# Gate and up in three chunks of 512, 352 and 512 columns, and the last half block of the down projection stacked

## The chip, the cores and the metric

The kernel runs on one core of a Trainium2 chip. The metric is device time in microseconds (us), the median of several executions. The core has TensorE (matrix products, into the eight banks of PSUM), VectorE, ScalarE, GpSimd and SyncE, each with a queue of its own; they wait for one another on semaphores.

## The reference

64 sequences of 64 tokens with 256 features go through a gated cross-attention on a context and then through a transformer layer whose weights come in two sets, "v" and "l": a mask picks the set for each token. What the change touches is the end of that layer, a gated MLP with 688 hidden features:

```python
mi = rms_norm(hidden_states, ln_post_attn_w)
v_out = jax.nn.silu(mi @ v_gate) * (mi @ v_up) @ v_down
l_out = jax.nn.silu(mi @ l_gate) * (mi @ l_up) @ l_down
hidden_states = hidden_states + jnp.where(vm, v_out, l_out)
```

## The kernel before

The kernel has two stages. The first runs over 32 pairs of sequences (128 tokens each) and computes all the attentions; it stores the rows to memory sorted by the set of weights that each token needs, and meanwhile splits all MLP weights into a high and a low part (`mlp_hi`, `mlp_lo`), so that a product of full precision is made of three fast ones: high by high, high by low, low by high (`split3`). The second stage runs over 33 tiles of 128 rows, each of one set of weights. Its order is written out by hand, one program for each engine, as a pipeline over tiles.

In the body of tile s TensorE does the following, in this order: the gate and up products of tile s; the transposes of the next tile's rows (`flip_rows`, into bank 6); the down products of the tile before (`down(s - 1)`, into bank 7); the transposes of the hidden features `hid` (six blocks of 128, into banks 4 and 5).

Gate and up have 688 columns each. They are computed in four chunks of 344 columns: bank 0 gets the first half of gate, bank 1 the first half of up, bank 2 the second half of gate, bank 3 the second half of up. Each chunk is six matmuls, for two blocks of the 256 input features. ScalarE takes the silu of a half of gate (into `sg`, line 760), and VectorE multiplies it by the half of up and the row's scale (into `hid`, line 1070). ScalarE also makes the squares for the next tile (line 741), the high part of the transposed rows (line 745) and the high part of the transposed hid (`hhi`, line 765); VectorE makes the low parts (lines 1050 and 1078), weighs the next rows (line 1046) and adds the residual of the tile before (`finish`, line 1056).

Down has a contraction of 688 features, five whole blocks of 128 and a sixth of which 48 rows are in use and the others are zero, so 18 matmuls of 256 columns. GpSimd gathers the rows (line 515), keeps their residual, takes the reciprocal root and scatters the finished rows (line 529).

In the trace, tiles that share memory go by the name of the first: `dense_hi` and `dense_lo` are the high and low parts of the transposed rows (ghi, glo), `qkv_hi` and `qkv_lo` those of the transposed hid (hhi, hlo), `kself` the gathered and weighed rows, `kexp` the silu (sg), `probs` the residual and the finished rows. All the matmuls of `split3` stand at line 1106, all transposes at line 1113.

Of the kernel before, what the change touches and what calls it, by code (L numbers as in the profile page):

```python
# [20 lines left out]
F32 = mybir.dt.float32  # L21
# [3 lines left out]
ALU = mybir.AluOpType  # L25
ACT = mybir.ActivationFunctionType
AX = mybir.AxisListType

P = 128
BATCH, SEQ, D, DC = 64, 64, 256, 128  # L30
TOK = BATCH * SEQ
PAIRS = TOK // P
KT = D // P
# [5 lines left out]
QUART = HQ * SEQ  # L39
FF = 688  # L40
FT = -(-FF // P)
FC = FF // 2
FIRST = 6
TILES = PAIRS + 1
EPS = 1e-6
# [18 lines left out]
def build(nc, a, out):  # L64
    ctx = ExitStack()
    with ctx:
        def sb(name, cols, dt=F32, parts=P):
            return ctx.enter_context(nc.sbuf_tensor(name, [parts, cols], dt))

        def sem(name):  # L70
            return ctx.enter_context(nc.semaphore(name))

        def two(make, name, *args):
            return [make(f"{name}{n}", *args) for n in range(2)]
# [23 lines left out]
        mlp_hi, mlp_lo = sb("mlp_hi", MLP, F32R), sb("mlp_lo", MLP, F32R)  # L98
# [61 lines left out]
        ss3, v3, rstd3 = two(sb, "ss3", 1), sb("v3", 1), two(sb, "rstd3", 1)  # L160
        ghi, glo = dense_hi[:, 0:D], dense_lo[:, 0:D]
        hhi, hlo = qkv_hi[:, 0:FT * P], qkv_lo[:, 0:FT * P]
        hid = sb("hid", FT * P)
# [4 lines left out]
        sg = kexp2[:, 0:FF]  # L168
# [18 lines left out]
        B = [ctx.enter_context(nc.psum_tensor(f"bank{n}", [P, 512], F32)) for n in range(8)]  # L187
# [46 lines left out]
             "idx_loaded", "fetch_done", "gi_copied", "si_copied", "ss3_done", "v3_done", "rstd3_done", "gw_done", "res_done",  # L234
             "gT_ready", "ghi_done", "glo_done", "dn_ready", "o_done"))
        g_loaded, out_stored = two(sem, "g_loaded"), two(sem, "out_stored")
        gu_ready = [sem(f"gu_ready{n}") for n in range(4)]
        sg_done, hid_done, hT_ready, hhi_done, hlo_done = (two(sem, n) for n in (
            "sg_done", "hid_done", "hT_ready", "hhi_done", "hlo_done"))

        def after(eng, s, v):

            if not (isinstance(v, int) and v <= 0):
                eng.wait_ge(s, v)
# [307 lines left out]
        def _(act):  # L552
            sc = nc.scalar
# [146 lines left out]
            def body(do):  # L700
                do(l_of_v, 2)
                do(square_h1, 3)
                do(copy_h1T, 3)
                do(mlp_high, 0)
                do(square_x1, 1)
                do(x_high, 0)
                do(copy_cqT, 3)
                do(exp_self(0), 2)
                do(l_of_k, 1)
                do(exp_self(1), 2)  # L710
                do(exp0, 0)
                do(split_qkv(0), 0)
                do(copy_pT(0), 2)
                do(l_of_q, 1)
                do(split_dense, 1)
                do(copy_pT(1), 2)
                do(exp_cross(0), 3)
                do(context_high, 0)
                do(exp_cross(1), 3)
                do(copy_p2T(0), 3)  # L720
                do(copy_p2T(1), 3)
                do(tanh, 0)
                do(split_qkv(1), 0)
                do(att_high, 2)
                do(square_fused, 0)
                do(copy_qT, 1)
                do(copy_kT, 1)
                do(catt_high, 3)
                do(copy_ckT, 1)
                do(copy_cv, 1)  # L730
                do(x1_high, 0)

            turns(act, body, 4)


            def square_row(s, p):
                act.wait_ge(g_loaded[p], 8 * (s - p) + 16)

                after(act, ss3_done, s)
                after(act, rstd3_done, s - 1)  # L740
                sc.activation(junk[:, :], g[p], ACT.Square, scale=D ** -0.5, accum_out=ss3[p][:, :]).then_inc(ss3_done, 1)

            def high(s):
                act.wait_ge(gT_ready, s + 1)
                sc.activation(ghi[:, :], B[6][:, 0:D], ACT.Copy).then_inc(ghi_done, 1)
# [6 lines left out]
            def body(s, p):  # L752
                last = isinstance(s, int) and s == TILES - 1
                if not last:
                    square_row(s + 1, 1 - p)
                act.wait_ge(rstd3_done, s + 1)
                for n in range(2):
                    act.wait_ge(gu_ready[2 * n], s + 1)
                    after(act, hid_done[n], s)
                    sc.activation(sg[:, n * FC:(n + 1) * FC], B[2 * n][:, 0:FC], ACT.Silu, scale=rstd3[p][:, :]).then_inc(sg_done[n], 1)  # L760
                if not last:
                    high(s + 1)
                for n, (lo, hi) in enumerate(((0, 4), (4, FT))):
                    act.wait_ge(hT_ready[n], s + 1)
                    sc.activation(hhi[:, lo * P:hi * P], B[4 + n][:, 0:(hi - lo) * P], ACT.Copy).then_inc(hhi_done[n], 1)  # L765
# [4 lines left out]
        def _(dve):  # L770
            ve = nc.vector
# [289 lines left out]
            def body(s, p):  # L1061
                last = isinstance(s, int) and s == TILES - 1
                if not last:
                    weigh(s + 1, 1 - p)
                dve.wait_ge(rstd3_done, s + 1)
                for n in range(2):
                    c = slice(n * FC, (n + 1) * FC)
                    dve.wait_ge(sg_done[n], s + 1)
                    dve.wait_ge(gu_ready[2 * n + 1], s + 1)
                    ve.scalar_tensor_tensor(hid[:, c], B[2 * n + 1][:, 0:FC], rstd3[p][:, 0:1], sg[:, c], ALU.mult, ALU.mult).then_inc(hid_done[n], 1)  # L1070
                if not last:
                    low(s + 1)
                if not (isinstance(s, int) and s == 0):
                    finish(s - 1, 1 - p)
                for n, (lo, hi) in enumerate(((0, 4), (4, FT))):
                    dve.wait_ge(hhi_done[n], s + 1)
                    c = slice(lo * P, hi * P)
                    ve.tensor_tensor(hlo[:, c], B[4 + n][:, 0:(hi - lo) * P], hhi[:, c].bitcast(F32), ALU.subtract).then_inc(hlo_done[n], 1)

            tiles(dve, body)  # L1080
            finish(TILES - 1, (TILES - 1) % 2)
# [2 lines left out]
        def _(pe):  # L1084
            te = nc.tensor

            def product(dst, parts, start=True):

                for n, (lhsT, rhs) in enumerate(parts):
                    last = te.matmul(dst, lhsT, rhs, start=start and n == 0, stop=n == len(parts) - 1, skip_group_check=True)  # L1090
                return last
# [6 lines left out]
            def split3(dst, xhi, xlo, whi, wlo, width, k_tiles, col, wait_low, end=True):  # L1098

                n, total = 0, 3 * k_tiles  # L1100
                for xs, ws in ((xhi, (whi, wlo)), (xlo, (whi,))):
                    if xs is xlo:
                        wait_low()
                    for k in range(k_tiles):
                        for w in ws:
                            last = te.matmul(dst, xs[:, k * P:(k + 1) * P], w[:, col(k)], start=n == 0, stop=end and n == total - 1, skip_group_check=True)  # L1106
                            n += 1
                return last
# [268 lines left out]
            def down(s, expert):  # L1377
                for n in range(2):
                    pe.wait_ge(hhi_done[n], s + 1)
                after(pe, o_done, s)  # L1380
                base = expert * DN + 2 * GU

                def wait_low():
                    for n in range(2):
                        pe.wait_ge(hlo_done[n], s + 1)
                split3(B[7][:, 0:D], hhi, hlo, mlp_hi, mlp_lo, D, FT, lambda k: bass.ds(base + k * D, D), wait_low).then_inc(dn_ready, 1)

            def expert_of(s):
                return pe.value_load(is_l[0:1, bass.ds(s, 1)], min_val=0, max_val=1)
# [3 lines left out]
            def body(s, p):  # L1393
                last = isinstance(s, int) and s == TILES - 1
                first = isinstance(s, int) and s == 0
                base = expert_of(s) * GU
                pe.wait_ge(ghi_done, s + 1)
                pe.wait_ge(glo_done, s + 1)
                for n in range(4):

                    after(pe, hid_done[n // 2], s)
                    c = (n % 2) * FF + (n // 2) * FC
                    split3(B[n][:, 0:FC], ghi, glo, mlp_hi, mlp_lo, FC, KT, lambda k: bass.ds(base + k * 2 * FF + c, FC),
                           lambda: None).then_inc(gu_ready[n], 1)
                if not last:
                    flip_rows(s + 1)
                if not first:
                    down(s - 1, expert_of(s - 1))
                for n, (lo, hi) in enumerate(((0, 4), (4, FT))):
                    for m in range(2):  # L1410
                        pe.wait_ge(hid_done[m], s + 1)
                    after(pe, hlo_done[n], s)
                    flip(B[4 + n], hid[:, lo * P:hi * P], hi - lo, hT_ready[n])
# [86 lines left out]
```

## Time and profile before

| | |
|---|---|
| median of 3 runs | 895.5 us (895.07 to 895.63) |
| profiled execution | 894.5 us |
| its span, first to last instruction | 892.7 us |
| mean granted TensorE clock | 0.981 |
| busy: TensorE, VectorE, ScalarE, GpSimd | 92%, 71%, 51%, 56% |

The span is what the trace covers. A granted clock of 1.00 is full speed. The busy shares are averages over both stages. In the trace, PE is TensorE's matmuls, PEld its weight loads, DVE is VectorE, ACT is ScalarE, POOL is GpSimd and SP is SyncE.

### The profile page before, as it was taken

The page shows a single profiled execution, that of the slowest core. Times are in us where ns is not written, and L with a number is a line of the kernel's source. Part 1 is how long each engine was busy: PE and PEld are TensorE (multiplying, and loading weights), DVE is VectorE, ACT ScalarE, POOL GpSimd, SP SyncE. Part 2 cuts the span into 40 slices and gives each one's busy share as a digit, 9 for nine tenths or more (in the row PEclk, how much of TensorE's full clock was granted, in tenths as well). Part 3 has the DMA queues.
Part 4 walks back from the last instruction along what each step waited for, and adds up shares of the span by engine and source line. Part 5 has one row for each costly group of instructions (what it writes and reads, how often), then busy time and mean ns, then how long its engine had stood idle before and what let it go on. Part 6 is the DMA issues. An engine that isn't in the chain of part 4 may idle for free.

```text
span 892.7 us, 23520 instructions
## 1 busy us (share of the span) xinstructions
PE 822.7 (92%) x7263; PEld 679.1 (76%) x7264; DVE 633.2 (71%) x1363; ACT 457.9 (51%) x1269; POOL 499.2 (56%) x1026
## 2 busy tenths in 40 slices
PE   3689999999999999999999999999579999999994
PEld 3457777777777777777777777776469999999994
DVE  3668888888888888888888888887334555445452
ACT  3346665565655656556665566655333344434331
POOL 1445556655566555665556655566146666666652
PEclk9989999999999999999999999999879999999998
DMA  7011111211112111121111211111001111111110
GB/s 219 27 34 47 43 41 42 65 51 41 39 39 65 51 41 39 39 65 51 41 39 39 65 51 41 39 39 32 13 25 38 35 41 37 40 38 39 41 35 17
DMA packets 49981, 40.74 MB, mean 46 GB/s; under 512 B 17728, under 2 KB 47362, under 8 KB 49954
## 3 DMA queue, kind: packets, MB, share of 16 engines
q1 hardware_dynamic: 45730, 31.84, 12.8%
q0 software_dynamic: 4224, 8.56, 3.2%
q8 instruction: 15, 0.25, 0.1%
q14 instruction: 12, 0.10, 0.0%
HBM read 25.14 MB, written 8.55 MB: 38 GB/s over the span
## 4 chain that ended last, share of the span: by engine, by line
PE 71%; DVE 22%; issue 2%; DMA 2%; ACT 1%; SPq 1%; POOL 0%; POOLq 0%; ACTq 0%; DVEq 0%
PE bank L1106 39%; PE bank L1113 13%; DVE x L926 4%; DVE rot L952 4%; PE bank L1240 4%; PE bank L1090 4%; PE bank L1256 4%; PE bank L1304 4%; DVE mx L872 2%; DVE bank L874 2%; DVE l_att L976 2%; DVE qk L937 1%; DVE att L882 1%; PE bank L1237 1%; DVE h L978 1%
## 5 line engine op out<-in xcount | busy, mean ns | idle before, releaser
L463 POOL TENSOR_TENSOR rot<-qk,trig 128x256 f32<-128x256 f32 x64 | 58.7, 937 | 86.9 <-DVE qk L937 86.9
L872 DVE TENSOR_REDUCE mx<-bank 128x8 f32<-128x512 f32 x128 | 87.8, 686 | 8.3 <-PE bank L1240 4.1
L874 DVE TENSOR_TENSOR bank<-bank,mx 128x512 f32<-128x512 f32 x128 | 89.5, 699 | 4.4
L409 POOL TENSOR_TENSOR tick<-nhalf 1x1 f32<-1x1 f32 x261 | 53.7, 206 | 64.9 <-DVE probs L1056 42.1
L1113 PEld LDWEIGHTS bank<-cst,probs 128*128 128x128 f32 x512 | 58.5, 141 | 39.8 <-issue 24.3
L1106 PE MATMUL bank<-mlp_hi,dense_hi 128*128 x264 | 87.5, 334 | 1.3 <-DVE dense_lo L1050 1.1
L481 POOL TENSOR_TENSOR kexp<-ckT,cst 128x1024 f32<-128x1024 f32 x32 | 61.0, 1905 | 44.2 <-PE bank L1304 41.7
L1106 PE MATMUL bank<-qkv_hi,x1hi 128*128 128x512 f32 x192 | 85.6, 446 | 0.0
L1106 PE MATMUL bank<-mlp_lo,dense_hi 128*128 x264 | 84.2, 321 | 0.0
L1113 PE MATMUL bank<-cst,probs 128*128 128x128 f32 x512 | 80.6, 280 | 3.3 <-ACT probs L685 3.0
L417 POOL TENSOR_TENSOR rstd<-v,nhalf 128x1 f32<-128x1 f32 x129 | 72.6, 563 | 10.1
L1106 PE MATMUL bank<-qkv_lo,x1hi 128*128 128x512 f32 x192 | 77.2, 402 | 0.0
L630 ACT ACTIVATE l_part<-bank,scal 128x256 f32<-128x256 f32 x96 | 45.3, 472 | 56.9 <-PE bank L1106 47.0
L1070 DVE SCALAR_TENSOR_TENSOR hid<-bank,rstd,kexp 128x344 f32<-128x344 f32 x66 | 37.8, 573 | 50.8 <-PE bank L1106 50.8
L765 ACT ACTIVATE qkv_hi<-bank 128x512 fp32r<-128x512 f32 x66 | 28.9, 488 | 72.1 <-PE bank L1113 72.1
L1106 PE MATMUL bank<-mlp_hi,dense_lo 128*128 x264 | 63.4, 322 | 0.0
L472 POOL TENSOR_TENSOR kself<-kT,cst 128x1024 f32<-128x1024 f32 x32 | 60.9, 1904 | 2.6 <-ACT kT L585 2.6
L415 POOL TENSOR_TENSOR v<-ss,eps 128x1 f32<-128x1 f32 x129 | 27.3, 212 | 60.2 <-ACT junk L590 53.5
L1106 PE MATMUL bank<-qkv_hi,x1lo 128*128 128x512 f32 x192 | 60.8, 398 | 0.0
L760 ACT ACTIVATE kexp<-bank,rstd 128x344 f32<-128x344 f32 x66 | 35.7, 541 | 42.5 <-PE bank L1106 41.7
L442 POOL TENSOR_TENSOR fused<-gmc,xin 128x256 f32<-128x256 f32 x32 | 23.3, 727 | 56.1 <-DVE gmc L922 56.1
L1106 PE MATMUL bank<-mlp_hi,qkv_hi 128*128 x198 | 51.1, 295 | 0.9 <-ACT qkv_hi L765 0.9
(221 smaller groups left out, 2435.1 us busy)
## 6 DMA issues: line engine op xcount, KB each, us to landing
xcT<-in_xcT SPq DMA_DIRECT2D x32, 192.0 KB, 2.4
vbd<-v_row SPq DMA_DIRECT2D x128, 34.0 KB, 1.9
mlp_raw<-in_mlp_w SPq DMA_DIRECT2D x32, 134.0 KB, 2.4
xin<-in_x SPq DMA_DIRECT2D x32, 128.0 KB
h_rows<-h SPq DMA_DIRECT2D x32, 128.0 KB, 1.8
vbd<-cv_row SPq DMA_DIRECT2D x128, 18.0 KB
cin<-in_ctx SPq DMA_DIRECT2D x32, 64.0 KB
mlp_lo<-in_qkv_w SPq DMA_DIRECT2D x2, 768.0 KB, 7.7
```

What stands on the lines that cost most here:

```text
L409: gp.tensor_tensor(tick[:, n:n + 1], nhalf[0:1, :], nhalf[0:1, :], ALU.add)
L417: gp.tensor_tensor(dst[:, :], v[:, :], nhalf[:, :], ALU.pow).then_inc(done, 1)
L463: gp.tensor_tensor(dst[:, :, lo:lo + HD // 2], src[:, :, hi:hi + HD // 2], trig[:, HD + lo:HD + lo + HD // 2].unsqueeze(1).to_broadcast([P ...
L472: gp.tensor_tensor(kself[:, :].rearrange("p (g h k) -> p g h k", g=4, h=HQ), kT[:, :].rearrange("p (g k) -> p g k", g=4).unsqueeze(2).to_b ...
L481: gp.tensor_tensor(kexp2[:, :].rearrange("p (b h k) -> p b h k", b=2, h=HH), ckT[:, :].rearrange("p (b k) -> p b k", b=2).unsqueeze(2).to_ ...
L630: sc.activation(l_part[:, c * D:(c + 1) * D], B[bank][:, D:2 * D], ACT.Copy, scale=scal[p][:, 1:2]).then_inc(lpart_done[c], 1)
L872: ve.tensor_reduce(ms, s3, AX.X, ALU.max).then_inc(m_done, 1)
L874: ve.tensor_tensor(s3, s3, ms.unsqueeze(2).to_broadcast([P, HH, SEQ]), ALU.subtract).then_inc(done[h], 1)
L926: ve.scalar_tensor_tensor(x1[p][:, :], fused[:, :], rstd0[:, 0:1], normw_bc[:, :], ALU.mult, ALU.mult).then_inc(x1_done, 1)
L1070: ve.scalar_tensor_tensor(hid[:, c], B[2 * n + 1][:, 0:FC], rstd3[p][:, 0:1], sg[:, c], ALU.mult, ALU.mult).then_inc(hid_done[n], 1)
L1106: last = te.matmul(dst, xs[:, k * P:(k + 1) * P], w[:, col(k)], start=n == 0, stop=end and n == total - 1, skip_group_check=True)
L1113: last = te.transpose(dst[:, t * P:(t + 1) * P], src[:, t * P:(t + 1) * P], ident)
```

## The change

Gate and up, which lie beside each other in the weights (1,376 columns), are computed in three chunks. Chunk 0 is 512 columns of gate into bank 0. Chunk 1 is 352 columns into bank 1: the last 176 of gate and the first 176 of up. Chunk 2 is the other 512 columns of up into bank 2. The silu is taken of 512 and of 176 columns, and VectorE's two products have 176 and 512 columns; the first of them waits for the second silu, since its columns of up and that silu share bank 1. Bank 3 isn't used in this stage any more.

In the sixth block of down, the low part of hid is written into partitions 64 to 127 of the high part's block (they were zero), and the host puts a second copy of the 48 rows of weights at rows 64 to 111 of the padded block. Two matmuls, by the high and by the low part of the weights, then do what three did. The product of the low parts, which `split3` leaves out, is thereby added for that block.

```diff
+LAST = (FT - 1) * P
+CHUNK = 512
+MID = 2 * FF - 2 * CHUNK
+OVER = FF - CHUNK
...
-        gu_ready = [sem(f"gu_ready{n}") for n in range(4)]
+        gu_ready = [sem(f"gu_ready{n}") for n in range(3)]
...
-                for n in range(2):
-                    act.wait_ge(gu_ready[2 * n], s + 1)
-                    after(act, hid_done[n], s)
-                    sc.activation(sg[:, n * FC:(n + 1) * FC], B[2 * n][:, 0:FC], ACT.Silu, scale=rstd3[p][:, :]).then_inc(sg_done[n], 1)
+                for n, c in ((0, slice(0, CHUNK)), (1, slice(CHUNK, FF))):
+                    act.wait_ge(gu_ready[n], s + 1)
+                    for m in range(2):
+                        after(act, hid_done[m], s)
+                    sc.activation(sg[:, c], B[n][:, 0:c.stop - c.start], ACT.Silu, scale=rstd3[p][:, :]).then_inc(sg_done[n], 1)
...
-                for n in range(2):
-                    c = slice(n * FC, (n + 1) * FC)
-                    dve.wait_ge(sg_done[n], s + 1)
-                    dve.wait_ge(gu_ready[2 * n + 1], s + 1)
-                    ve.scalar_tensor_tensor(hid[:, c], B[2 * n + 1][:, 0:FC], rstd3[p][:, 0:1], sg[:, c], ALU.mult, ALU.mult).then_inc(hid_done[n], 1)
+                for m in range(2):
+                    dve.wait_ge(sg_done[1], s + 1)
+                    dve.wait_ge(gu_ready[1 + m], s + 1)
+                    c, bank = ((slice(0, OVER), B[1][:, OVER:MID]), (slice(OVER, FF), B[2][:, 0:CHUNK]))[m]
+                    ve.scalar_tensor_tensor(hid[:, c], bank, rstd3[p][:, 0:1], sg[:, c], ALU.mult, ALU.mult).then_inc(hid_done[m], 1)
...
-                    c = slice(lo * P, hi * P)
-                    ve.tensor_tensor(hlo[:, c], B[4 + n][:, 0:(hi - lo) * P], hhi[:, c].bitcast(F32), ALU.subtract).then_inc(hlo_done[n], 1)
+                    c = slice(lo * P, min(hi * P, LAST))
+                    last = ve.tensor_tensor(hlo[:, c], B[4 + n][:, 0:c.stop - c.start], hhi[:, c].bitcast(F32), ALU.subtract)
+                    if n:
+                        c = slice(LAST, LAST + P)
+                        last = ve.tensor_tensor(hhi[P // 2:P, c], B[4 + n][0:P // 2, P:2 * P], hhi[0:P // 2, c].bitcast(F32), ALU.subtract)
+                    last.then_inc(hlo_done[n], 1)
...
-                split3(B[7][:, 0:D], hhi, hlo, mlp_hi, mlp_lo, D, FT, lambda k: bass.ds(base + k * D, D), wait_low).then_inc(dn_ready, 1)
+                split3(B[7][:, 0:D], hhi, hlo, mlp_hi, mlp_lo, D, FT - 1, lambda k: bass.ds(base + k * D, D), wait_low, end=False)
+                product(B[7][:, 0:D], [(hhi[:, LAST:LAST + P], w[:, bass.ds(base + (FT - 1) * D, D)]) for w in (mlp_hi, mlp_lo)],
+                        start=False).then_inc(dn_ready, 1)
...
-                for n in range(4):
-
-                    after(pe, hid_done[n // 2], s)
-                    c = (n % 2) * FF + (n // 2) * FC
-                    split3(B[n][:, 0:FC], ghi, glo, mlp_hi, mlp_lo, FC, KT, lambda k: bass.ds(base + k * 2 * FF + c, FC),
+                for n, c, width in ((0, 0, CHUNK), (1, CHUNK, MID), (2, CHUNK + MID, CHUNK)):
+
+                    after(pe, (sg_done[0], hid_done[0], hid_done[1])[n], s)
+                    split3(B[n][:, 0:width], ghi, glo, mlp_hi, mlp_lo, width, KT, lambda k: bass.ds(base + k * 2 * FF + c, width),
                            lambda: None).then_inc(gu_ready[n], 1)
...
         padded[:FF] = v[f"{L1}{e}_down"]
+        padded[LAST + P // 2:FF + P // 2] = padded[LAST:FF]
```

## Rows read from the trace of the kernel before

**Rows 1.** The page: busy us of each engine (share of the span) and instructions.
```profile
PE 822.7 (92%) x7263; PEld 679.1 (76%) x7264; DVE 633.2 (71%) x1363; ACT 457.9 (51%) x1269; POOL 499.2 (56%) x1026
```
**Rows 2.** One stretch: length, busy PE, PEld, DVE, ACT, POOL, clock, DMA share, GB/s.
```profile
700.00:740.00 40.00, 40.00 (x295) 39.89 (x294) 20.16 (x41) 16.27 (x42) 25.72 (x72) 1.00 0.12 39
```
**Rows 3.** Groups on TensorE, 640 to 893: busy us, mean ns, idle before, releaser.
```profile
L1106 PE MATMUL bank<-mlp_hi,dense_hi 128*128 x264 | 87.5, 334 | 1.3 <-DVE dense_lo L1050 1.1 <-issue 0.2
...
L1106 PE MATMUL bank<-mlp_hi,qkv_hi 128*128 x198 | 51.1, 295 | 0.9 <-ACT qkv_hi L765 0.9
...
L1113 PE MATMUL bank<-cst,hid 128*128 128x128 f32 x198 | 27.1, 273 | 0.6 <-DVE hid L1070 0.6
```
**Rows 4.** Timeline: first load of gate/up, tiles 1 and 32 (start, us, instruction).
```profile
660.60 0.19 PEld L1106 LDWEIGHTS bank<-mlp_hi,dense_hi 128*128 128x128 f32 x1 [0.41 <-issue]
...
871.42 0.19 PEld L1106 LDWEIGHTS bank<-mlp_hi,dense_hi 128*128 128x128 f32 x1
```
**Rows 5.** Timeline of one tile: weight loads at the ends of gate/up and down.
```profile
742.34 0.19 PEld L1106 LDWEIGHTS bank<-mlp_lo,dense_hi 128*128 128x128 f32 x1
...
745.96 0.30 PEld L1113 LDWEIGHTS bank<-cst,kself 128*128 128x128 f32 x2
...
746.33 0.19 PEld L1106 LDWEIGHTS bank<-mlp_lo,qkv_hi 128*128 128x128 f32 x1
...
748.37 0.68 PEld L1113 LDWEIGHTS bank<-cst,hid 128*128 128x128 f32 x6
```
**Rows 6.** Timeline of the first stage: loads for 256 columns, then for 512 (four).
```profile
407.59 0.19 PEld L1106 LDWEIGHTS bank<-wg_lo,xhi 128*128 128x128 f32 x1
...
407.83 0.19 PEld L1106 LDWEIGHTS bank<-wg_lo,xhi 128*128 128x128 f32 x1
...
415.70 0.19 PEld L1106 LDWEIGHTS bank<-qkv_lo,x1hi 128*128 128x128 f32 x1
...
416.40 0.42 PEld L1106 LDWEIGHTS bank<-qkv_hi,x1lo 128*128 128x128 f32 x2
```
**Rows 7.** Timeline of the same tile as rows 5: VectorE.
```profile
741.88 0.42 DVE L1056 TENSOR_TENSOR probs<-bank,probs 128x256 f32<-128x256 f32 x1 [1.31 <-PE bank L1106]
...
743.88 0.72 DVE L1046 TENSOR_TENSOR kself<-kself,wpost_bc 128x256 f32<-128x256 f32 x1
...
746.38 0.57 DVE L1070 SCALAR_TENSOR_TENSOR hid<-bank,rstd,kexp 128x344 f32<-128x344 f32 x1 [1.29 <-PE bank L1106]
```
**Rows 8.** Groups by shape, VectorE and ScalarE: busy us, mean ns, idle before.
```profile
L952 DVE TENSOR_TENSOR rot<-qk,trig 128x512 f32<-128x512 f32 x32 | 39.0, 1220 | 0.0
...
L1070 DVE SCALAR_TENSOR_TENSOR hid<-bank,rstd,kexp 128x344 f32<-128x344 f32 x66 | 37.8, 573 | 50.8 <-PE bank L1106 50.8
L937 DVE SCALAR_TENSOR_TENSOR qk<-bank,scal,l_part 128x256 f32<-128x256 f32 x64 | 30.5, 476 | 0.2
L1078 DVE TENSOR_TENSOR qkv_lo<-bank,qkv_hi 128x512 fp32r<-128x512 f32 x33 | 22.8, 691 | 20.2 <-ACT qkv_hi L765 20.2
...
L1078 DVE TENSOR_TENSOR qkv_lo<-bank,qkv_hi 128x256 fp32r<-128x256 f32 x33 | 13.7, 415 | 0.0
...
L990 DVE TENSOR_TENSOR cattlo<-bank,catthi 128x128 fp32r<-128x128 f32 x32 | 8.9, 278 | 0.9 <-ACT catthi L585 0.9
...
L760 ACT ACTIVATE kexp<-bank,rstd 128x344 f32<-128x344 f32 x66 | 35.7, 541 | 42.5 <-PE bank L1106 41.7 <-issue 0.8
```
**Rows 9.** Timeline of tile 0: the second product and the transposes behind it.
```profile
658.86 0.57 DVE L1070 SCALAR_TENSOR_TENSOR hid<-bank,rstd,kexp 128x344 f32<-128x344 f32 x1 [1.30 <-PE bank L1106]
...
659.58 0.85 PE L1113 MATMUL bank<-cst,hid 128*128 128x128 f32 x6 [0.61 <-DVE hid L1070]
```
**Rows 10.** Timeline of the last tile: VectorE's low parts, the first down matmul's load.
```profile
878.73 1.02 DVE L1078 TENSOR_TENSOR qkv_lo<-bank,qkv_hi 128x512 fp32r<-128x512 f32 x2 [0.64 <-ACT qkv_hi L765]
...
879.18 0.18 PEld L1106 LDWEIGHTS bank<-mlp_hi,qkv_hi 128*128 128x128 f32 x1 [1.14 <-issue]
```
**Rows 11.** Timeline of the same tile as rows 5: GpSimd's gather.
```profile
747.04 1.09 POOL L515 DMA_INDIRECT kself<-h_rows,gi  x1 [0.56 <-issue]
```

More of the change, by code:

```diff
@@ L41 @@
 FT = -(-FF // P)
-FC = FF // 2
+LAST = (FT - 1) * P
+CHUNK = 512
+MID = 2 * FF - 2 * CHUNK
+OVER = FF - CHUNK
 FIRST = 6
```

## The prediction

> **What bounds the kernel now.** I read the page's busy row first, then a stretch of 40 us, then the groups of TensorE instructions in the last stage, and last the order of time inside one tile. The busy row says TensorE 92% [rows 1], an average over two stages. The change touches only the second one, the tiles, from about 650 us on: there, in 40 us, TensorE is busy for all 40, VectorE for 20, ScalarE for 16, GpSimd for 26, at a granted clock of 1.00, that is the 2.4 GHz level [rows 2]. A busy TensorE is not yet a saturated one, so I went to the groups: the gate/up products have 1.3 us of idle time ahead of them in all 33 tiles, the down products 0.9, the transposes of hid 0.6 [rows 3]. So no wait ends last in this stage; what TensorE's own queue costs is what a tile costs. Gate/up of tile 1 begins at 660.60 and of the last tile at 871.42, 31 tiles later: 6.80 us a tile [rows 4].
>
> Matmul durations overlap, so I take prices from start to start. Weight loads keep step with the matmuls one for one and their starts are easy to count. In one tile: load 2 of gate/up at 742.34, load 25 (the first of the row transposes) at 745.96: 3.62 over 23, 0.1574 us for a matmul of 344 columns. Load 2 of down at 746.33, first load of the hid transposes at 748.37: 2.04 over 17, 0.120 us for 256 columns [rows 5]. For 512 columns this stage has no row. The projections of the first stage do, with the same split into high and low parts: 415.70, 415.94, 416.17, 416.40, so 0.70 over 3, 0.2333 us [rows 6].
>
> **The change, step by step.**
>
> *Gate/up.* Before, 4 chunks by 6 matmuls of 344 columns: 24 x 0.1574 = 3.778 us. After, 12 of 512 and 6 of 352, the same 8,256 columns. From 344 to 512 the price rises by 75.9 ns for 168 columns, 0.452 each, so 352 costs 0.161. Sum: 12 x 0.2333 + 6 x 0.161 = 2.800 + 0.966 = 3.766. Six instructions fewer save 0.012 us a tile, nearly nothing, because the three prices are close to proportional to the columns: 0.469, 0.458 and 0.456 ns per column. Bounds for 512: the line through 256 and 344 (0.425 per column) gives 0.2288, a sum of 3.711 and a saving of 0.067; three steps of the projections read with the 10 ns rounding against me (0.71 over 3, 0.2367) and 352 at 0.1615 give 3.809, a loss of 0.031. I take 0.2333: it is a measured row of that width. That its address was fixed, while here a register holds it, is no reason for more: 256-column matmuls of the first stage with fixed addresses begin at 407.59 and, two on, at 407.83, the same 0.12 that down pays with a register [rows 5, 6].
>
> *Down.* Five whole blocks keep 15 matmuls. The sixth, 48 rows of 128 in use, took 3 and takes 2, since the low part stands in partitions 64 to 127 beside a second copy of the weights. One matmul of 256 columns goes: 0.120 us a tile. The duplicate weights fill rows that were zero, so every load and DMA keeps its size.
>
> *Silu and the gating product.* ScalarE now waits for chunk 0 whole (6 x 0.233 = 1.40 us instead of 0.94), and VectorE's first product waits for the second silu. Cover: the second product, now 512 columns, is what the hid transposes wait for. Before it ran from 746.38 to 746.95 and the transposes' first load came at 748.37, 1.42 us later, behind the row transposes and down [rows 5, 7]. After, it starts at the same place behind gate/up. A price for 512: a plain subtraction of that width from a bank takes 0.69; at 256 columns the scalar_tensor_tensor form reads 0.476 against 0.415, so I take 0.75 against the 0.573 of 344. The upper bound is the dearest 512 row, 1.22 (rot) [rows 8]. Down is 0.12 shorter. The cover left is 1.42 - 0.18 - 0.12 = 1.12 us, with 1.22 still 0.65. The 512-column silu (344 columns took 0.541, so 512 at most 0.81 in proportion) is over before chunk 1 ends, 0.97 us behind chunk 0; the silu and the product of 176 (below the 0.541 and 0.573 of 344 [rows 8], together under 1.12) fit inside chunk 2's 1.40. Price 0. Without the cover each 0.1 us would cost 33 x 0.1 = 3.3 us.
>
> *Lower parts.* VectorE's second subtraction (0.415) becomes two of 128 columns, one of them on 64 partitions from 0 into 64: 0.28 each by the 128-column row [rows 8], +0.15 us. No row shows the half with 64 partitions; at the most it costs the 0.415 of 256 columns, +0.28. Queued behind it is the weighing of the next rows (743.88 to 744.60), for which TensorE's row transposes wait, at 745.96 [rows 5, 7]: 1.36 us of cover, 1.08 at that bound. Price 0.
>
> *The ends.* Tile 0 has no down to hide behind: its second product ends at 659.43, and TensorE follows at 659.58 after 0.61 us of idle time [rows 9]. There +0.18 us is paid once (0.12 to 0.65). At the last tile down begins at 879.18, its 12 high matmuls take 12 x 0.12 = 1.44, to 880.62, and VectorE is ready with the low parts at 878.73 + 1.02 = 879.75 [rows 10]: after, 10 high matmuls end 0.24 earlier and VectorE 0.15 to 0.28 later, still over 0.3 us of cover, and the matmul is saved there too. Nothing moves past SP's or GpSimd's queue. GpSimd's loop runs from the finished tile (741.88 + 0.42 = 742.30) over scatter, rows kept and rsqrt to the end of the gather (747.04 + 1.09 = 748.13), 5.83 us of 6.80 [rows 7, 11], a margin of about 1 us.
>
> *Sum.* 33 tiles x (0.120 + 0.012) = 4.36, less 0.18: 4.2 us. The profiled execution took 894.5 (span 892.7), so 890.3 on its own scale; the median of the runs shown is 895.5, 1.0 above it, so I forecast **891.3**, 0.47% less.
>
> **Rivals.** (1) *A fixed price per matmul.* If what lies above the pure column time is paid per instruction, 0.120 - 256/2.4 ns = 13.3 ns each, 512 columns would cost 0.2266 and 352 0.160: 3.679, a saving of 0.099 + 0.120 a tile, 7.2 - 0.2 = 7.0 us, 888.5. The row of 512 speaks against it: 0.2333 is 20 ns above the column time. The Trainium skill's page TensorEngine Tiling (Array Packing), section Instruction Overhead, gives each matmul about 60 cycles of overhead; as an estimate by that, 25 ns at 2.4 GHz, seven fewer would save 0.28 us a tile and the time would be about 886; the gate/up rows, 14 ns above 344/2.4, do not agree. (2) *Another loop paces the tile*: GpSimd's gather and scatter, or the rows' landing, give back what TensorE saves, and the time stays at 895.5. For it: GpSimd is the second busiest here. Against it: it would need a loop of 6.8 us where 5.83 is read. (3) *Slower: the late second product.* VectorE's 512-column product ends behind the down matmuls, and TensorE stands still ahead of the hid transposes in every tile. It costs something from 1.12 us of delay on, and eats the gain at 1.25; at 1.35 the time is 895.5 + 3.3 = 898.8. For it: both silus now stand ahead of both products. Against it: the cover, and 20 us of idle VectorE in 40.
>
> **How the numbers follow.** My forecast has 0.82, rival (1) 0.08, rival (2) 0.06, rival (3) 0.04. About 0.2% (1.8 us) is what a measurement of this kernel can tell from no change, so faster means below 893.7: 0.90, same 0.06, slower 0.04. The likeliest case's own range: best 33 x 0.187 = 6.2 us, 889.3; worst 33 x 0.089 - 0.65 = 2.3, 893.2. The spread of the three runs (0.56) goes on both ends and gives 888.7 to 893.7, which leaves out rivals (2) and (3) and the far side of (1).
>
> **What would show it.** Right: gate/up starts 6.67 us apart; weight loads 0.233 apart in chunks 0 and 2, 0.161 in chunk 1; 17 down matmuls; no idle time ahead of hid's transposes but in tile 0, where it is near 0.8 us (0.61 now). Wrong: loads of the 512-column chunks at 0.244 or more (12 x 0.011 eats the 0.132), or idle time ahead of the transposes in each tile.

## The result, and the profile after

The changed kernel takes 891.4 us (median of 8 runs, 889.99 to 894.1) where the kernel before takes 895.3 in the runs beside it: a ratio of 0.9958, 95% interval 0.9947 to 0.997, so by the ratio 3.8 us faster (2.7 to 4.7). The forecast was 891.3. The profiled execution took 889.99, with a span of 888.2.

The last stage is as full as it was. First the changed kernel's stretch from 700 to 740 us, which answers to [rows 2], then its groups on TensorE from 636 us on, which answer to [rows 3]:

```profile
700.00:740.00 40.00, 40.00 (x260) 36.62 (x259) 21.69 (x48) 17.18 (x42) 26.09 (x72) 1.00 0.12 39
```

```profile
L1114 PE MATMUL bank<-mlp_hi,dense_hi 128*128 x198 | 76.7, 388 | 1.3 <-DVE dense_lo L1054 1.1 <-issue 0.2
...
L1114 PE MATMUL bank<-mlp_hi,qkv_hi 128*128 x165 | 43.5, 299 | 0.9 <-ACT qkv_hi L769 0.9
...
L1121 PE MATMUL bank<-cst,hid 128*128 128x128 f32 x198 | 27.0, 273 | 0.8 <-DVE hid L1074 0.8
```

Matmuls per 40 us fall from 295 to 260, busy time stays 40.00 at a clock of 1.00, and the idle time ahead of the groups is what it was, but for 0.2 us ahead of hid's transposes. The gain is therefore in the length of a tile. The timeline has the first weight load of gate/up of tiles 1 and 32 here:

```profile
660.38 0.19 PEld L1114 LDWEIGHTS bank<-mlp_hi,dense_hi 128*128 128x128 f32 x1 [0.41 <-issue]
...
867.16 0.19 PEld L1114 LDWEIGHTS bank<-mlp_hi,dense_hi 128*128 128x128 f32 x1
```

That is 206.78 over 31, 6.670 us a tile, against 6.801 [rows 4]: 0.130 less, where the forecast had 0.132. What a tile is made of is read most easily from the chain of work that ended last, whose columns are start, length, and what ran how many times. One tile of the kernel before (gate/up, row transposes, down, hid transposes):

```profile
742.50 3.78 PE bank L1106 x24
746.27 0.22 PE bank L1113 x2
746.49 2.15 PE bank L1106 x18
748.64 0.66 PE bank L1113 x6
```

and one of the changed kernel, in which line 1098 is the stacked pair:

```profile
700.77 3.76 PE bank L1114 x18
704.53 0.22 PE bank L1121 x2
704.75 1.79 PE bank L1114 x15
706.54 0.24 PE bank L1098 x2
706.78 0.66 PE bank L1121 x6
```

Gate/up goes from 3.78 to 3.76 (to 3.73 in the tile behind this one) and down from 2.15 to 1.79 + 0.24 = 2.03. Six matmuls fewer in gate/up are worth 0.02 to 0.05 us, one fewer in down 0.12.

### The profile page after: what moved, and what is told of

It is laid out like the page before. It is cut to its first block, busy times and chain, and to the rows that moved or that the text cites. A ratio compares the mean times of both kernels' runs of the same rounds, so it can differ in the third digit from the quotient of the medians.

```text
span 888.2 us, 22991 instructions
## 1 busy us (share of the span) xinstructions
PE 818.2 (92%) x7032; PEld 656.0 (74%) x7033; DVE 638.5 (72%) x1396; ACT 462.3 (52%) x1269; POOL 498.9 (56%) x1026
## 4 chain that ended last, share of the span: by engine, by line
PE 70%; DVE 22%; issue 2%; DMA 2%; ACT 1%; SPq 1%; POOL 0%; POOLq 0%; ACTq 0%; DVEq 0%
PE bank L1114 38%; PE bank L1121 13%; PE bank L1098 5%; DVE x L930 4%; DVE rot L956 4%; PE bank L1248 4%; PE bank L1264 4%; PE bank L1312 4%; DVE mx L876 2%; DVE bank L878 2%; DVE l_att L980 2%; DVE qk L941 2%; DVE att L886 1%; PE bank L1245 1%; DVE h L982 1%
## 5 line engine op out<-in xcount | busy, mean ns | idle before, releaser
L1114 PE MATMUL bank<-mlp_hi,dense_hi 128*128 x198 | 76.7, 388 | 1.3 <-DVE dense_lo L1054 1.1
L1114 PE MATMUL bank<-mlp_lo,dense_hi 128*128 x198 | 73.8, 373 | 0.0
L1074 DVE SCALAR_TENSOR_TENSOR hid<-bank,rstd,kexp 128x176 f32<-128x176 f32 x66 | 38.0, 576 | 46.7 <-ACT kexp L764 28.1
L1114 PE MATMUL bank<-mlp_hi,dense_lo 128*128 x198 | 57.7, 372 | 0.0
L588 ACT ACTIVATE probs2T<-bank 128x512 f32<-128x512 f32 x64 | 38.3, 600 | 25.0 <-PE bank L1121 25.0
L688 ACT ACTIVATE probs<-bank,rstd 128x512 f32<-128x512 f32 x64 | 44.0, 689 | 11.9 <-DVE bank L878 11.8
```

The costliest lines, as they stand in the source:

```text
L688: sc.activation(probs2[:, h * HALF:(h + 1) * HALF], B[6 + h][:, :], ACT.Exp, scale=rstd2[p][:, :]).then_inc(p2_done[h], 1)
```

## The experiments

**Which part saves.** The two parts were run alone. The chunks alone keep the down of the kernel before (one of the places of the edit, against the changed kernel; the subtraction and the weights' second copy go back with it):

```diff
-                split3(B[7][:, 0:D], hhi, hlo, mlp_hi, mlp_lo, D, FT - 1, lambda k: bass.ds(base + k * D, D), wait_low, end=False)
-                product(B[7][:, 0:D], [(hhi[:, LAST:LAST + P], w[:, bass.ds(base + (FT - 1) * D, D)]) for w in (mlp_hi, mlp_lo)],
-                        start=False).then_inc(dn_ready, 1)
+                split3(B[7][:, 0:D], hhi, hlo, mlp_hi, mlp_lo, D, FT, lambda k: bass.ds(base + k * D, D), wait_low).then_inc(dn_ready, 1)
```

> The three chunks alone, down with 18 matmuls as before. By the prediction: 33 x 0.012 saved, 0.18 lost in tile 0: 0.2 us faster, ratio 0.9998. By the starts of matmuls in the changed kernel's trace (gate/up 3.83 us where it was 3.862 before): 33 x 0.032 - 0.1 = 1.0 us faster, ratio 0.999. By the rival of a fixed price per matmul (13.3 ns): 33 x 0.099 - 0.2 = 3.1 us faster, ratio 0.9965.

Measured: 895.1 against 895.3, a ratio of 0.9994 (0.9985 to 1.0002). The interval holds no change as well. The rival of a fixed price per matmul (0.9965) is outside it; the prediction's 0.9998 and the 0.999 from the starts of matmuls are both inside. The tiles tell more than the times. The first load of gate/up of tiles 1 and 32:

```profile
661.34 0.19 PEld L1110 LDWEIGHTS bank<-mlp_hi,dense_hi 128*128 128x128 f32 x1 [0.40 <-issue]
...
871.67 0.19 PEld L1110 LDWEIGHTS bank<-mlp_hi,dense_hi 128*128 128x128 f32 x1
```

That is 210.33 over 31, 6.785 us a tile, 0.016 less than the 6.801 of the kernel before.

The stacking alone keeps the four chunks (places of the edit, against the kernel before):

```diff
-                    c = slice(lo * P, hi * P)
-                    ve.tensor_tensor(hlo[:, c], B[4 + n][:, 0:(hi - lo) * P], hhi[:, c].bitcast(F32), ALU.subtract).then_inc(hlo_done[n], 1)
+                    c = slice(lo * P, min(hi * P, LAST))
+                    last = ve.tensor_tensor(hlo[:, c], B[4 + n][:, 0:c.stop - c.start], hhi[:, c].bitcast(F32), ALU.subtract)
...
+                product(B[7][:, 0:D], [(hhi[:, LAST:LAST + P], w[:, bass.ds(base + (FT - 1) * D, D)]) for w in (mlp_hi, mlp_lo)],
+                        start=False).then_inc(dn_ready, 1)
```

> The stacked half block alone, gate and up in four chunks of 344 as before. By the prediction 33 x 0.120 = 4.0 us faster, ratio 0.9956, as fast as the whole change within 0.2 us. By the starts in the changed kernel's trace (down 2.119 where it was 2.229) 33 x 0.110 = 3.6 us, ratio 0.996. If the stacking were not what saves, ratio 1.

Measured: 891.65, a ratio of 0.9961 (0.9948 to 0.9975), 3.7 us. Nearly the whole gain is the one matmul of 256 columns that each tile loses. Its chain, and its first loads of tiles 1 and 32:

```profile
721.91 3.78 PE bank L1111 x24
725.69 0.22 PE bank L1118 x2
725.91 1.79 PE bank L1111 x15
727.69 0.24 PE bank L1095 x2
```

```profile
661.41 0.19 PEld L1111 LDWEIGHTS bank<-mlp_hi,dense_hi 128*128 128x128 f32 x1 [0.41 <-issue]
...
868.60 0.19 PEld L1111 LDWEIGHTS bank<-mlp_hi,dense_hi 128*128 128x128 f32 x1
```

That is 207.19 over 31, 6.684 us a tile, 0.117 less. The two parts together make 0.133, and the change has 0.130.

**A gap that was not forecast.** TensorE's sequencer is the part that goes through its program and hands the matmuls on. Its own records (waits, register operations, lookups, branches), which the views shown so far leave out, have something new in the changed kernel. The loop's body holds two tiles, so every second tile lies behind the loop's branch. In 13 of these 14 tiles the first load of gate/up comes 95 ns behind the start of the last register operation, and 10 to 63 ns (once nearly 0.2 us) later behind the load before it than in the other tiles. In the kernel before there is none of this from tile 2 on, nor with the chunks alone; with the stacking alone it is there in five tiles, in four of them by no more than 8 ns. The sequencer stands at the wait for the weighed rows; then it looks up the set of weights for down (a median of 0.303 us for the 64 lookups from 660 to 880 us, and some register work), issues down and the transposes, passes the branch and looks up the next tile's set. The changed kernel was run again beside a version in which the first of these lookups is made ahead of the wait:

```diff
+                if not first:
+                    expert = expert_of(s - 1)
                 if not last:
                     flip_rows(s + 1)
                 if not first:
-                    down(s - 1, expert_of(s - 1))
+                    down(s - 1, expert)
```

> The changed kernel again, beside the others on one chip. The trace of it shows TensorE's first weight load of gate/up exactly 95 ns behind the last register operation of its own sequencer in every second tile (those behind the loop's branch), so that the tile is 0.01 to 0.2 us longer there. Theory A (a new wait, on TensorE's own instruction issue): these gaps are there again, about 0.5 us in all, and the runs lie farther apart than those of the kernel before. Theory B (the sum of the prediction, no new wait; the gaps are chance): no such gaps in this profile. Time by both 890 to 892, ratio 0.995 to 0.997.

> The changed kernel, with the lookup of down's set of weights moved ahead of the row transposes on TensorE's queue, so that its 0.6 us of sequencer time passes while the queue waits for VectorE anyway. The arithmetic is the same. Theory A (the issue behind the branch has become a wait): the gaps ahead of gate/up vanish, tiles are 6.65 us instead of 6.67, 0.5 us faster than the changed kernel (ratio to before 0.995 if that has 0.9958), and the runs lie closer together. Theory B (no such wait): the same time as the changed kernel.

Measured: 891.35 for the changed kernel (890.70 to 892.25; ratio 0.9953, 0.994 to 0.9966), 891.63 with the earlier lookup (890.71 to 892.02; 0.9954, 0.9941 to 0.9967). The gaps were there again in the first profile and gone in the second. The time is the same and the runs lie no closer together. So theory A was right about where the gaps come from and wrong about their worth: with the earlier lookup all tiles from tile 3 on are 6.667 us, while without it the tiles that have no gap are mostly shorter, 6.63 to 6.66, and give most of it back. Why they are shorter stays open.

**How much room is left.** That small price hid something larger. One operation on VectorE, whose result nothing in this stage uses, was put ahead of the weighing of the next rows, in the changed kernel, in the version with the earlier lookup, and in the kernel before:

```diff
                 if not last:
+                    ve.tensor_tensor(rot1[:, 0:D], rot1[:, 0:D], wpost_bc[:, :], ALU.max)
                     weigh(s + 1, 1 - p)
```

> The changed kernel with one more operation of 256 columns (about 0.42 us) on VectorE ahead of the weighing of the next rows; it changes nothing that is computed. By the prediction's cover (1.36 us from the end of the weighing to the transposes that use it, 1.1 left after the change) it costs nothing: as the changed kernel, ratio 0.9955. By the theory of the issue path (TensorE's sequencer stands at the wait for the weighed rows and only then looks up down's weights, issues down, passes the loop's branch and looks up the next tile's weights; behind the branch this is at its limit) every second tile loses about 0.4: 14 x 0.42 = 6 us slower than the changed kernel (4 to 8), ratio about 1.002.

> The same later weighing, together with the lookup of down's weights moved ahead of the wait. By the issue path there are now 0.6 us of room, so the delay of 0.42 costs nothing: as the changed kernel, ratio 0.9955. If the delay of the weighing costs by another way (the transposes themselves late), it costs here what it costs without the moved lookup.

> The kernel before with the same later weighing. By the issue path: from the end of the weighing to the next gate/up it has 4.72 us behind the branch, of which the path takes about 4.2, so 0.5 us of room: nothing, ratio 1.000. That is the room which the change has used up (its tile is 0.13 shorter, its weighing up to 0.49 later). By the prediction's cover nothing either.

Measured: 898.7 (ratio 1.0041, 1.0028 to 1.0054), 891.3 (0.9955, 0.994 to 0.997) and 895.6 (1.0007, 0.9992 to 1.0022). The same operation on VectorE, of some 0.4 us, costs 7.4 us in the changed kernel, nothing once the lookup is moved, and nothing that can be told in the kernel before. That the transposes themselves come late is thereby out as a cause: the moved lookup doesn't help them. The waits of TensorE's weight loads from 660 to 880 us (in total, how often, the longest) name it; "issue" there means that no release which the profile shows ended the wait. They are, for the changed kernel, for it with the later weighing, and for that with the earlier lookup:

```profile
PEld bank L1114 <- issue: 1.7, 3, 1.1
```

```profile
PEld bank L1115 <- issue: 6.7, 15, 0.5
PEld bank L1122 <- issue: 1.0, 1, 1.0
```

```profile
PEld bank L1115 <- issue: 1.5, 2, 1.1
PEld bank L1122 <- issue: 1.0, 1, 1.0
```

At the line of gate/up and down there are fifteen waits on issue where there were three, and 14 tiles of that stretch lie behind the branch. The chain of the kernel with the later weighing shows one of them, between the hid transposes and gate/up:

```profile
701.84 0.66 PE bank L1122 x6
702.49 0.20 issue
702.70 3.99 PE bank L1115 x18
```

Why the changed kernel has so little room is read from the weighing in the second tile of the loop's body, which the branch follows, with that tile's first load of gate/up, in the kernel before and in the changed one:

```profile
735.42 0.19 PEld L1106 LDWEIGHTS bank<-mlp_hi,dense_hi 128*128 128x128 f32 x1
...
737.08 0.42 DVE L1046 TENSOR_TENSOR kself<-kself,wpost_bc 128x256 f32<-128x256 f32 x1
```

```profile
693.83 0.19 PEld L1114 LDWEIGHTS bank<-mlp_hi,dense_hi 128*128 128x128 f32 x1
...
695.77 0.63 DVE L1050 TENSOR_TENSOR kself<-kself,wpost_bc 128x256 f32<-128x256 f32 x1
```

It ends 2.08 us behind that load before and 2.57 after, 0.49 later, of which the operation itself makes 0.21. With the chunks alone it is 2.07, with the stacking alone 2.57, so it is the stacked part that took most of the room. In the first tile of the body it hardly moved (2.38 and 2.35). Why the weighing takes 0.63 us in these tiles stays open.

**The late second product.** One and two operations of 512 columns were put ahead of the second product of the changed kernel:

```diff
                 for m in range(2):
+                    if m:
+                        for t in (rot1, qk)[:1]:
+                            ve.tensor_tensor(t[:, :], t[:, :], t[:, :], ALU.max)
                     dve.wait_ge(sg_done[1], s + 1)
```

(`[:2]` for two.) In the changed kernel the second product stands to the hid transposes behind it like this, in the timeline:

```profile
704.63 0.75 DVE L1074 SCALAR_TENSOR_TENSOR hid<-bank,rstd,kexp 128x512 f32<-128x512 f32 x1 [0.56 <-PE bank L1114]
...
706.51 0.68 PEld L1121 LDWEIGHTS bank<-cst,hid 128*128 128x128 f32 x6
```

> The changed kernel with one more operation of 512 columns (0.69 to 0.75 us) on VectorE ahead of the second product, to test rival (3) and the cover of 1.12 us that the prediction gives the second product (the trace of the changed kernel has 1.13 from its end to the transposes' first load). Expected: nothing in tiles 1 to 32, 0.7 us once in tile 0: about 892. If the cover is smaller than read, some tenths of a us in every tile, 10 us and more.

> The changed kernel with two more operations of 512 columns on VectorE ahead of the second product, 1.4 to 1.5 us. By the cover of 1.13 us less the semaphore's way (about 0.15): 0.4 to 0.5 us of idle time ahead of the transposes of hid in each of 31 tiles, 13 to 16 us slower than the changed kernel, and the wait shows there by name. If the point from which rival (3) decides lies elsewhere, the idle time says where.

Measured: 891.3 and 896.0, each in one run; beside the second the kernel before took 894.65, also in one run. The first is as expected but says nothing of the cover: VectorE had 0.56 us of idle time there, the operation went into it, and the second product begins 0.96 us behind the first (at 744.92 and 745.88) as it did without it (0.95, at 703.68 and 704.63). The second missed twice, in size (4.7 us instead of 13 to 16) and in place. Its VectorE, TensorE's loads and its chain in one tile:

```profile
739.52 0.68 DVE L1073 TENSOR_TENSOR rot<-rot 128x512 f32<-128x512 f32 x1
...
740.12 0.69 DVE L1073 TENSOR_TENSOR qk<-qk 128x512 f32<-128x512 f32 x1
740.72 0.75 DVE L1077 SCALAR_TENSOR_TENSOR hid<-bank,rstd,kexp 128x512 f32<-128x512 f32 x1
...
742.04 0.68 PEld L1124 LDWEIGHTS bank<-cst,hid 128*128 128x128 f32 x6
...
743.17 0.19 PEld L1117 LDWEIGHTS bank<-mlp_hi,dense_hi 128*128 128x128 f32 x1 [0.44 <-issue]
```

```profile
742.31 0.66 PE bank L1124 x6
742.96 0.21 issue
743.17 3.99 PE bank L1117 x18
```

The product ends at 740.72 + 0.75 = 741.47, 0.57 ahead of the transposes' first load at 742.04, where it was 706.51 - 705.38 = 1.13 without the operations. So the two delay it by 0.56 us only; the rest of them goes into the idle time. It still ends ahead of the transposes, and yet TensorE stands for 0.44 ahead of the next gate/up. To tell which of its waits the sequencer passes too late, the lookup was moved here too (the two edits shown above, together):

> The kernel with the second product held back by two operations, with the lookup of down's weights moved ahead of the wait for the weighed rows. Without the moved lookup the held kernel took 896.0, with no idle time ahead of the transposes of hid but 0.4 us in every second tile ahead of gate/up. Theory C (TensorE's sequencer stands at the wait for hid behind down, and from there the branch and the next tile's lookup take 1.6 us, more than the 0.65 us of transposes): the moved lookup lies ahead of that wait, so it helps nothing, 895 to 897 and tiles of 7.1 us behind the branch. Theory D (the wait for the weighed rows still binds): the gap vanishes, 891 to 892.

Measured: 897.3, one run, with 14 such waits, 6.2 us in all:

```profile
PEld bank L1117 <- issue: 6.2, 14, 0.7
PEld bank L1124 <- issue: 1.1, 1, 1.1
```

Theory D is out, and the sequencer's own records bear theory C out. In the tile shown without the moved lookup it stands at its wait for hid from 741.05 to 741.51, where in the changed kernel's tile at 698.83 it passes after 0.05 us; then come the branch, the next lookup (from 742.22 to 742.53) and its register work, and the first load of gate/up at 743.17, 1.65 us behind the wait. The transposes themselves take 0.66. Of the 0.56 us of delay 0.44 showed, so this wait had about 0.12 us of room in the changed kernel (an estimate from these two numbers), not 1.12.

## Where the prediction was right and where not, point by point

- *What bounds the stage.* TensorE's queue sets the tile: shown by the tile's length, which fell by what was taken out of the queue, 0.130 us for 0.132, and by each part alone.
- *Gate/up, 0.012 us a tile.* The chain has 0.02 to 0.05, and the tile with the chunks alone is 0.016 shorter. Loads of 512 columns follow each other by 0.23 us and of 352 by 0.16, from the timeline of the changed kernel:

```profile
700.63 0.19 PEld L1114 LDWEIGHTS bank<-mlp_lo,dense_hi 128*128 128x128 f32 x1
700.87 0.19 PEld L1114 LDWEIGHTS bank<-mlp_hi,dense_hi 128*128 128x128 f32 x1
701.10 0.19 PEld L1114 LDWEIGHTS bank<-mlp_lo,dense_hi 128*128 128x128 f32 x1
...
702.18 0.19 PEld L1114 LDWEIGHTS bank<-mlp_hi,dense_hi 128*128 128x128 f32 x1
702.34 0.19 PEld L1114 LDWEIGHTS bank<-mlp_lo,dense_hi 128*128 128x128 f32 x1
```

  The price read in the first stage [rows 6] holds here, with addresses from a register.
- *Down, 0.120 us a tile.* 0.12 by the chain, 0.117 by the tile with the stacking alone.
- *VectorE's prices.* The 512-column product takes 0.750 where 0.75 was taken, and the two halves of the subtraction 0.280 and 0.283:

```profile
L1074 DVE SCALAR_TENSOR_TENSOR hid<-bank,rstd,kexp 128x512 f32<-128x512 f32 x33 | 24.8, 750 | 18.6 <-PE bank L1114 18.6
...
L1085 DVE TENSOR_TENSOR qkv_hi<-bank,qkv_hi 64x128 fp32r<-64x128 f32 x33 | 9.4, 283 | 0.5
L1082 DVE TENSOR_TENSOR qkv_lo<-bank,qkv_hi 128x128 fp32r<-128x128 f32 x33 | 9.2, 280 | 0.0
```

- *Tile 0, +0.18 us.* TensorE's idle time ahead of the transposes there goes from 0.61 [rows 9] to 0.78:

```profile
658.46 0.75 DVE L1074 SCALAR_TENSOR_TENSOR hid<-bank,rstd,kexp 128x512 f32<-128x512 f32 x1 [0.56 <-PE bank L1114]
...
659.36 0.85 PE L1121 MATMUL bank<-cst,hid 128*128 128x128 f32 x6 [0.78 <-DVE hid L1074]
```

- *The lower parts, +0.15 to 0.28 us of delay for the weighing.* It ended 0.49 later in the second tile of the loop's body, and no later in the first. The prediction read its cover in a first tile (743.88, [rows 7]).
- *The covers: the step that failed.* The prediction counted 1.36 us from the weighing to the row transposes, 1.08 left at the worst, and 1.12 from the second product to the hid transposes, and priced both at nothing. The prices were nothing, and the 1.12 is there to that place (1.13). But these were not the covers: some 0.4 us more ahead of the weighing cost 7.4 us, and 0.56 more ahead of the second product 4.7. I counted to the matmul that uses the data; the wait stands earlier, on TensorE's sequencer, with lookups, the issue of down and a branch queued behind it. The change itself used up the first of them, as the gaps ahead of gate/up show; the kernel before still bore the delay. So it was luck that the price of nothing, and with it the time, came out: the reason given for it doesn't hold.
- *The rivals.* The fixed price per matmul fell with the chunks alone. With it falls, for this kernel, the estimate from the Trainium skill's page TensorEngine Tiling (Array Packing), section Instruction Overhead, if its about 60 cycles are read as paid on top of the columns: 25 ns for each of seven matmuls, with the columns of the one in down, would have given 886. No other loop paced the tile. The late second product costs nothing in the change itself; where two operations made it later it showed ahead of gate/up, not ahead of the transposes, and from less delay than the 1.12 us that the prediction gave.

## What to carry to other kernels

Price a wider or narrower matmul from start to start, by columns first: merging chunks of 344 into 512 and 352 saved almost nothing here, while removing one matmul with its columns saved its whole price. When an engine is full, as TensorE here, count the room of a wait not to the instruction that uses the data but to the moment from which its sequencer can still issue everything behind the wait in time; lookups and branches count there, and a lookup that doesn't need the data belongs ahead of the wait. A change that costs nothing can still use up such room, so test it with a small delay, and check in the trace that the delay really moved what it was meant to move.

## What the runs showed that was not expected

TensorE's sequencer can set the length of a tile while TensorE still looks full: with the later weighing it is busy for 39.31 us of the 40 from 700 to 740. No engine's busy time counts the sequencer's work, and it is the releaser "issue" in the waits (15 times, 6.7 us, with the later weighing) that points at it. And gaps of some tens of ns ahead of gate/up in every second tile cost nothing that could be measured, since the tiles without a gap ran up to 36 ns shorter than where there were no gaps at all.
